# Moving the PSUM copies of a dense graph attention stage from VectorE to ScalarE

### What does this kernel compute?

```python
s_i = x @ w_i
s_j = x @ w_j
e = leaky_relu(s_i[dst] + s_j[src], 0.01)
e_max = segment_max(e, dst)
e_exp = exp(e - e_max[dst])
alpha = e_exp / segment_sum(e_exp, dst)[dst]
out = segment_sum(alpha[:, None] * x[src], dst)
x = layernorm(x + relu(out))
```

### What does the change do?

In layer 0 all seven copies of a block and the copy of its sum (`go`) are issued by ScalarE; VectorE has the two passes and the small maximum. Layers 1 and 2 keep their division.

```diff
-ACT_TURNS = (0, 2, 3, 5, 6)
-DVE_TURNS = (1, 4)
...
+        ACT_TURNS, DVE_TURNS = ((0, 2, 3, 5, 6), (1, 4)) if l else (range(TURNS), ())
...
+        def go(eng, move, j):
+
+            eng.wait_ge(summed, j + 1)
+            if j >= 2:
+                eng.wait_ge(back, j - 1)
+            move(ots[:, j % 2, :], m.bank[6][0:D, 0:P]).then_inc(gone, 1)
...
             for j in range(NB):
+                if l == 0 and j:
+                    go(act, act.copy, j - 1)
                 for n, g in enumerate(ACT_TURNS):
                     copy(j, g)
                     if g == 2 and j:
                         land(j - 1)
                     if n < PIECES and j + 1 < NB:
                         exp(j + 1, n)
+            if l == 0:
+                go(act, act.copy, NB - 1)
             land(NB - 1)
...
             for j in range(NB):
-                if j:
-                    go(j - 1)
+                if l and j:
+                    go(dve, dve.tensor_copy, j - 1)
                 if j + 2 < NB:
                     most_of(j + 2, 0)
-                copy(j, 1)
-                if l and j + 2 < NB:
-                    most_of(j + 2, 1)
-                    most_of(j + 2, 2)
-                copy(j, 4)
+                if l:
+                    copy(j, 1)
+                    if j + 2 < NB:
+                        most_of(j + 2, 1)
+                        most_of(j + 2, 2)
+                    copy(j, 4)
+                    if j + 2 < NB:
+                        most_of(j + 2, 3)
                 if j + 2 < NB:
-                    if l:
-                        most_of(j + 2, 3)
                     highest(j + 2)
-            go(NB - 1)
+            if l:
+                go(dve, dve.tensor_copy, NB - 1)
```

More of the change, by code:

```diff
@@ L1848, in copy @@
                 dve.tensor_copy(to, bank).then_inc(copied_d, 1)
[L1850 to L1854, removed]
             for j in range(2):
```

### Where does the old version spend its time?

One profiled execution on the slowest core, in us unless ns is written; L12 is line 12 of the kernel. 1 busy time (PEld: TensorE's weight loads), 2 busy tenths in 40 slices (PEclk: granted clock), 3 DMA queues, 4 the chain that ended last, 5 costly groups with the idle time before them and its releaser, 6 DMA issues. The chain is left out here.

```text
span 5019.4 us, 76248 instructions
## 1 busy us (share of the span) xinstructions
PE 3040.1 (61%) x17712; PEld 2096.2 (42%) x17713; DVE 3091.3 (62%) x6808; ACT 1462.1 (29%) x3642; POOL 2134.7 (43%) x2053
## 2 busy tenths in 40 slices
PE   1466665767999999346464645375355545555542
PEld 0111124555666666235454545332244334443332
DVE  4799975554343343455565656677576767766668
ACT  0157732333444344100000000050233333333333
POOL 1146622110000000377777777103666656666640
PEclk9977776877899899555555555588577777777776
DMA  3012213220431332244444444307776666666660
GB/s 82 25 67 99 102 42 129 90 98 7 151 120 53 129 118 76 73 106 110 105 109 105 108 105 100 30 1 295 240 220 208 212 185 200 211 208 211 210 157 7
DMA packets 374087, 615.24 MB, mean 123 GB/s; under 512 B 154392, under 2 KB 299454, under 8 KB 360898
## 3 DMA queue, kind: packets, MB, share of 16 engines
q1 hardware_dynamic: 305730, 405.94, 24.3%
q0 software_dynamic: 68096, 206.45, 16.2%
HBM read 388.38 MB, written 80.72 MB: 93 GB/s over the span
## 5 line engine op out<-in xcount | busy, mean ns | idle before, releaser
L662 POOL DMA_INDIRECT c_g<-table,c_stage x1664 | 1714.8, 1031 | 741.4 <-issue 469.2
L716 PE MATMUL bank<-c_parts,c_oh_n 128*128 x4992 | 408.7, 237 | 512.3 <-ACT c_raw L797 244.2
L716 PEld LDWEIGHTS bank<-c_parts,c_oh_n 128*128 128x128 bf16 x4992 | 332.8, 115 | 639.6 <-issue 607.1
L730 PE MATMUL bank<-c_wp,skip 128*128 128x264 f32 x1664 | 534.1, 476 | 40.2 <-DVE c_wp L932 37.7
L1755 PE MATMUL bank<-a_pt,d_v 128*64 128x128 f32 (+1 forms) x3750 | 522.7, 287 | 0.0
L1435 PE MATMUL bank<-ct_oh 128*128 128x392 bf16 x1200 | 351.9, 423 | 192.9 <-DVE ct_oh L1407 111.3
L1755 PEld LDWEIGHTS bank<-a_pt,d_v 128*64 128x64 f32 (+1 forms) x3750 | 415.6, 141 | 103.1 <-issue 76.3
L1407 DVE TENSOR_SCALAR ct_oh<-ct_iota_b,gr_k 128x392 bf16<-128x392 f16 x1200 | 438.4, 432 | 16.0 <-PE bank L1435 5.8
L730 PE MATMUL bank<-c_wp,c_oh_e 128*128 128x72 f32 x1664 | 382.8, 425 | 75.9 <-DVE c_wp L932 67.6
L730 PEld LDWEIGHTS bank<-c_wp,skip 128*128 128x128 f32 x1664 | 372.8, 235 | 133.7 <-issue 34.8
L1746 PE MATMUL bank<-ident,a_sm 128*128 128x128 f32 x1875 | 332.7, 301 | 144.0 <-DVE a_pt L1848 115.1
(11 more groups left out here) (517 smaller groups left out, 4144.5 us busy)
## 6 DMA issues: line engine op xcount, KB each, us to landing
a_lg<-logc SPq DMA_DIRECT2D x75, 1568.0 KB, 6.6
c_keep<-c_g SPq DMA_DIRECT2D x208, 528.0 KB, 4.4
logc<-ct_out SPq DMA_DIRECT2D x200, 196.0 KB, 1.9
table<-p_rb SPq DMA_DIRECT2D x25, 1364.0 KB, 4.7
c_keep<-c_g SPq DMA_DIRECT2D x104, 288.0 KB, 3.4
c_dlw<-flat_dl SPq DMA_DIRECT2D x52, 512.0 KB, 5.0
c_g<-table,c_stage POOLq DMA_INDIRECT x1664
c_dlw<-flat_dl SPq DMA_DIRECT2D x104, 256.0 KB
```

What stands on the lines that cost most here:

```text
L662: pool.indirect_dma_start(g[:, s, j, :], None, m.table[l], bass.IndirectOffsetOnAxis(ap=stage[:, k // RING % 2, at:at + 1], axis=0))\
L716: mm = pe.matmul(m.bank[k % 2][:, j * Q:(j + 1) * Q], oh_n[:, k % SLOTS, j * P:(j + 1) * P], parts[:, bass.ds(bs[j // GU], 1), part, :], s ...
L730: mm = pe.matmul(sums(k, j // GU), oh_e[:, k % 2, j, :], wp[:, k % 2, j, :], start=(j % GU == 0), stop=(j % GU == GU - 1))
```

### How long did it take before?

| | |
|---|---|
| median of 3 runs | 5024.24 us (5020.82 to 5025.1) |
| profiled execution | 5021.52 us, span 5019.4 us |
| layer 0's `attend`, from the trace | about 767 to 1208 us of the span |
| busy from 860 to 960 us | PE 69.67, DVE 51.10, ACT 36.51, POOL 17.27 us |
| granted TensorE clock, 860 to 960 us | 0.80 |
| busy and clock in layer 1, 1350 to 1450 us | PE 100.00, DVE 41.03, ACT 47.10 us; 1.00 |

### What did the forecast say?

The prediction took a loop between VectorE and TensorE to bound layer 0's `attend`; 23 blocks falling from 17.07 to about 10.56 us give 150 us, the first a little more, so 5024 less 151 is 4873 us, range 4861 to 4886.

### Faster or slower?

The kernel now needs 2.8% less time.

| | before | after |
|---|---|---|
| median | 5022.53 us (4 runs, 5011.66 to 5025.1) | 4879.89 us (4 runs, 4871.9 to 4886.89) |
| ratio | | 0.972, 95% interval 0.9706 to 0.9733 |
| profiled execution | 5021.52 us, span 5019.4 | 4886.89 us, span 4884.8 |
| one block of layer 0's `attend` | 17.07 us | 10.55 us |
| busy from 900 to 1000 us: PE, DVE, ACT | 70.24, 49.31, 35.26 us | 96.53, 66.81, 71.21 us |

The forecast was 4873 us, in a range of 4861 to 4886. The profiled execution of the kernel after is the slowest of its four; by the medians the gain is 142.6 us.

A forecast was written before the change was run, and what follows sets the result against it.

The forecast's parts named there:

- What bounds the stage: Layer 0's `attend`: a VectorE-TensorE loop, 17.07 us per block, TensorE idle 4.67 us until VectorE's group 1 copy behind both passes.
- a pair of copies: Layer 0's `attend`: the copies TensorE waited for, now to sit in ScalarE's queue between exponentials.
- second remark: Layer 0's `attend`: VectorE cannot begin its passes early, as the copy of the previous block's sum stands ahead of them.
- TensorE as the next bound: Layer 0's `attend` after the change: TensorE becomes the bound at 10.56 us per block, read at the stage's end.
- ScalarE, put at some 9 us per block: Layer 0's `attend`: ScalarE's copies, exponentials and reads, some 9 us per block, less than TensorE needs.
- The clock: Layer 0's `attend`: with no long idle time, TensorE's clock should stay at full speed.
- VectorE below the bound: Layer 0's `attend`: both passes about 9.7 us, the first 5.93 us when GpSimd works at the same time.
- The sum, and the step that missed: Layer 0's `attend`: 23 blocks from 17.07 to about 10.56 us, 150 us, plus a little from the first; 5024 less 151.
- The way to the other side: Layer 0's `attend`: ScalarE's fixed order makes seven round trips at half clock, some 30 us per block, near 5310 us; slower 0.02.

### Why the prediction came out as it did

The forecast was 4873 us; the changed kernel took 4879.89 us, 0.972 of before (interval 0.9706 to 0.9733), inside the range of 4861 to 4886 us. By the medians the gain was 142.6 us where 151 were forecast. The main cause of the gain is that one copy, that of the second group of turned weights (group 1), stood behind two passes of 3.47 and 3.42 us in VectorE's program and TensorE waited 4.67 us for it in each block. With that copy alone moved to ScalarE the kernel took 4874.75 us, the whole gain.

- **What bounds the stage.** The forecast said a loop between VectorE and TensorE, closed by that copy. It held. Where it spoke of a pair of copies that TensorE waited for, it was the one alone: all 115.1 us that TensorE's turnings waited for VectorE in the stage, 4.67 us per block and 12.33 us in the first, stood ahead of the turning that needs group 1's copy. The kernel with the copy left in place and everything else moved took 4952.89 us, and TensorE still waited 2.29 us per block for it. The forecast's second remark, that the copy of the sum keeps the passes from starting early, is a real but smaller part: there that copy was moved to ScalarE with the others, the first pass started 2.2 us ahead of the block, and the wait shrank from 4.67 to 2.29 us; it is worth nothing once the copy of group 1 is out of the way.
- **That the work has to leave VectorE.** The forecast did not claim it, but neither did it ask whether another order would do. With all copies on VectorE and only their places changed (group 1 ahead of both passes, group 4 between them) the block fell to the same 10.56 us and the kernel took 4866.77 us. VectorE was busy for 82.54 of 100 us there, some 8.7 us per block, which fits under TensorE's 10.56 us; the order of its program was at fault.
- **TensorE as the next bound, 10.56 us per block.** Read from the last blocks of the stage before, where no passes are left, and measured as 10.55 us in the middle of the stage after. ScalarE, put at some 9 us per block, was busy for 71.21 of 100 us (some 7.5 us per block) and did not bind: TensorE's turnings wait 14.4 us in the whole stage for its copies, against 10.5 us before.
- **The clock.** The forecast said full speed without long idle times; the granted clock from 900 to 1000 us went from 0.80 to 1.00. Of the 6.52 us per block, 4.67 are the wait itself; four transposes fell from 1.09 and 1.12 to 0.66 us each time and one group of eight matmuls from 1.97 to 1.09 us, together 1.77 us (granted clock 0.50 from 904.40 to 907.30 before, 1.00 from 909.90 to 911.50 after). The Trainium skill, page "TensorE: Matmul & The Clock Gate", section "HAM oscillation — how this bites in real kernels", tells of waits between short groups of matmuls that let the clock fall anew in each turn of a loop. By that rule, the trace agrees: the transposes behind the wait took 1.09 us before and 0.66 us after.
- **VectorE below the bound.** The forecast reckoned with 9.7 us for both passes while GpSimd works at the same time. That is what the first blocks show, and only those: in the middle the first pass takes 3.48 us, because VectorE waits 3.22 us for TensorE between two blocks and GpSimd does its 2.88 us in that gap.
- **The sum, and the step that missed.** 151 us were forecast for the stage and 152.0 us came. The step that missed is the last one, "5024 less 151 is 4873 us", which let everything behind the stage stand still. In the profiled execution, the slowest of the four, the code behind it took 18.6 us more: 6.3 us in the preparation of layer 1 (transposes and projections ahead of its `attend`), 6.5 us from layer 1's end through layer 2, 5.6 us in the sparse layers, 0.2 us in layer 1's `attend`. The 5.6 us of the sparse layers lie within what the other kernels show there (3001.4 to 3013.5 us, with the same code). The forecast stayed inside its range because this part was small, not because it had been foreseen.
- **What lengthened the preparations.** The 6.3 and 6.5 us are TensorE's clock: in the preparations of layers 1 and 2 it was at full speed for some 3 us and then fell to half, where before it stayed at full speed for some 10 us. It also rose later, 5.1 to 5.3 us after the preparation's first transpose where the kernels with the long grant had 3.5 to 4.7 us. A busier stage ahead does not bring it about by itself, since two other kernels with the same 10.56 us block kept the 67 us of before, and layer 1's `attend`, of the same length within 0.2 us in these kernels, stands between the two preparations. The Trainium skill, page "TensorE: Matmul & The Clock Gate", section "What's actually happening", says that the chip does not begin its watch on activity with the kernel's own work, so that the point of transition depends on when the first matmul lands and differs from run to run. By that rule a shift of the start alone could do it, and the late rise in the trace would fit. Two profiled executions of the changed kernel rose within 0.2 us of each other, so a difference from run to run is not shown here; a kernel that only shifts the start was not run, and what sets the moment stays open.
- **The way to the other side.** A round trip per group at half clock, 30 us per block, did not occur: the block took 10.55 us. The 30 us were not worked out from any row, and 23 blocks of them would have given some 5321 us, not 5310.

### What carries over to other kernels?

When an engine is the releaser in a long wait but is far from fully busy, look at what stands ahead of the releasing instruction in its program before moving work to another engine: here a change of order gave the same block time as moving three copies (10.56 us against 10.55 us). The block time that remains can often be read before any change, from the ends of the stage where the suspected work is missing. And leave room in the range for TensorE's clock in short stages behind the change: two preparations cost 12.8 us more in one kernel than in its neighbours, with the same instructions.

### What did the runs show of the hardware?

An instruction of VectorE with one element per partition can take 2.46 us. In the kernel with the copy of group 1 alone moved, the small maximum, usually 0.16 us, starts at 915.83 while GpSimd's pass over 128x3136 runs from 915.40 for 2.88 us, and it ends at 918.29, just as that pass does (918.28). The same holds in the kernel with all but that copy moved:

```profile
908.85 2.88 POOL L1731 TENSOR_SCALAR a_y<-d_sj,d_si 128x3136 f32<-128x3136 f32 x1 [11.53 <-DVE a_most L1841]
909.27 2.46 DVE L1849 TENSOR_TENSOR a_top<-a_most,d_e 128x1 f32<-128x1 f32 x1
```

Both end at 911.73. The copy from PSUM that ran beside the same GpSimd pass, at 908.67, took its usual 0.68 us. The first pass over 128x3136, which reads two tiles in SBUF, took 5.93 us instead of 3.47 where it started 0.2 us after GpSimd's, and with the order alone changed it took 3.54 us where it caught only the end of it. The Trainium skill, page "SBUF — State Buffer", section "Who interferes with whom", says that a VectorE instruction with two inputs in SBUF and a GpSimd instruction that reads SBUF shut each other out for the whole of the one that came first. By that rule, the trace agrees, down to an instruction of one column: the small maximum, of 0.16 us by itself, was held until the GpSimd pass ended.

A wait of 2.29 us in TensorE did and did not cost the clock, in alternate blocks of one stage: the granted clock behind it was 1.00 in blocks of 12.88 us and 0.50 in blocks of 14.41 us.
